# First stage of a four-layer hybrid: another token order of the input load, and VectorE for half of the projection's evictions

## What was changed

Input row `p + 128 j` goes to partition p, slot j, where it was row `32 p + j`. A turned group is then 512 consecutive tokens, and its signs are written to `xs` in one stretch of 1 KB per partition, where they were written with a step of 32 elements. VectorE evicts the two convolved halves of each chunk (bank m), and ScalarE the two gate halves; the semaphore `proj_out` is split in two. The two small copies of the mean move from VectorE to ScalarE. SyncE's loop over the images is unrolled.

```diff
-                        sp.dma_start(X[:], x_in[1:][b].rearrange("(p j) c -> p j c", j=T)).then_inc(x_loaded, 16)
+                        sp.dma_start(X[:], x_in[b + 1].rearrange("(j p) c -> p j c", j=T)).then_inc(x_loaded, 16)
                     for c in range(CH):
-                        sp.wait_ge(proj_out, START + b * 32 + c * 4 + 4)
+                        sp.wait_ge(z_made, START + b * 16 + c * 2 + 2)
...
-                sp.dma_start(X[:], x_in[0].rearrange("(p j) c -> p j c", j=T)).then_inc(x_loaded, 16)
-                with sp.Fori(0, 3) as b:
-                    batch(b, False)
-                batch(3, True)
+                sp.dma_start(X[:], x_in[0].rearrange("(j p) c -> p j c", j=T)).then_inc(x_loaded, 16)
+                for b in range(4):
+                    batch(b, b == 3)
...
                     for i in range(4 * CH):
                         c, m = i // 4, i % 4
                         if i >= 2:
-                            pe.wait_ge(proj_out, START + b * 32 + i - 1)
+                            pe.wait_ge((xp_made, z_made)[(i - 2) % 4 // 2], START + b * 16 + (i - 2) // 4 * 2 + i % 2 + 1)
...
                 with act.Fori(0, 4) as b:
+                    act.wait_ge(csum_mm, START + b + 1)
+                    nc.scalar.activation(csum[:], ps_sum[0:96, 0:1], ACT.Copy).then_inc(csum_out, 1)
+                    act.wait_ge(mean_mm, START + b + 1)
+                    nc.scalar.activation(negmean[:], ps_sum[0:96, 0:1], ACT.Copy).then_inc(mean_out, 1)
...
-                        out = xs[:].rearrange("c (p j) -> c j p", j=T)[:, 4 * g:4 * g + 4, :]
-                        nc.scalar.activation(out, psT[g % 2][:], ACT.Sign, bias=negmean[:]).then_inc(xs_made, 1)
+                        nc.scalar.activation(xs[:, g * 512:(g + 1) * 512], psT[g % 2][:].rearrange("c j p -> c (j p)"), ACT.Sign, bias=negmean[:]).then_inc(xs_made, 1)
                     for i in range(4 * CH):
                         c, m = i // 4, i % 4
-                        act.wait_ge(proj_mm, START + b * 32 + i + 1)
-                        if m < 2:
-                            if i < 2:
-
-                                act.wait_ge(v_made, START + b * 16)
-                            nc.scalar.activation(xp[:, m, c * 512:(c + 1) * 512], psX[i % 2][0:96, :], ACT.Identity,
-                                                 scale=s_in[:, m:m + 1], bias=b_in[:, m:m + 1]).then_inc(proj_out, 1)
-                        else:
-
+                        if m >= 2:
+                            act.wait_ge(proj_mm, START + b * 32 + i + 1)
                             act.wait_ge(z_stored[c % 2], START + b * 128 + c // 2 * 32)
                             nc.scalar.activation(zt[:, c % 2, m - 2, :], psX[i % 2][0:96, :], ACT.Silu,
-                                                 scale=s_in[:, m:m + 1], bias=b_in[:, m:m + 1]).then_inc(proj_out, 1)
+                                                 scale=s_in[:, m:m + 1], bias=b_in[:, m:m + 1]).then_inc(z_made, 1)
                         if m == 3:
                             if c == 0:
                                 act.wait_ge(conv_mm, START + b * 16)
-                            act.wait_ge(proj_out, START + b * 32 + c * 4 + 2)
+                            act.wait_ge(xp_made, START + b * 16 + c * 2 + 2)
...
                 with dve.Fori(0, 4) as b:
-                    dve.wait_ge(csum_mm, START + b + 1)
-                    nc.vector.tensor_copy(csum[:], ps_sum[0:96, 0:1]).then_inc(csum_out, 1)
-                    dve.wait_ge(mean_mm, START + b + 1)
-                    nc.vector.tensor_copy(negmean[:], ps_sum[0:96, 0:1]).then_inc(mean_out, 1)
+                    dve.wait_ge(t_made, START + b * 16)
+                    dve.wait_ge(v_made, START + b * 16)
+                    for i in range(2 * CH):
+                        c, m = i // 2, i % 2
+                        dve.wait_ge(proj_mm, START + b * 32 + c * 4 + m + 1)
+                        nc.vector.tensor_scalar(xp[:, m, c * 512:(c + 1) * 512], psX[m][0:96, :], s_in[:, m:m + 1], b_in[:, m:m + 1],
+                                                ALU.mult, ALU.add).then_inc(xp_made, 1)
```

More of the change, by code:

```diff
@@ L154, in conv_branch @@
         turned, xs_made = sem("turned"), sem("xs_made")
-        proj_mm, proj_out, t_made = sem("proj_mm"), sem("proj_out"), sem("t_made")
+        proj_mm, xp_made, z_made, t_made = sem("proj_mm"), sem("xp_made"), sem("z_made"), sem("t_made")
         z_stored, u_stored = [sem("z_stored0"), sem("z_stored1")], [sem("u_stored0"), sem("u_stored1")]
```

## The program it belongs to

```python
x = x + _L0_conv_ref(_gn(x), ...)      # _gn: groups of 3 channels; only the sign of (x - mean) is used

xz = bilinear(x, W_in, s_in, b_in)     # (sign(x) @ sign(W_in - mean).T) * s_in + b_in, 96 -> 384
xp, z = jnp.split(xz, 2, axis=-1)      # 192 convolved channels, 192 gate channels
t = bq_quad(xc + move0_b)              # sign; xc is xp with channels first
t = conv3x3(t, Wb) + conv_b + rp_b0    # 192 -> 192, signs of the weights, one scale a channel
t = where(t >= 0, t, prelu_a * t) + rp_b1 + xc
xconv = silu(t)                        # u; then its sign in four orders of the tokens
...                                    # the gate is silu(z), used at the end of the layer
```

## The kernel as it stood

| what | value |
|---|---|
| time, median of 3 | 14,786.2 us |
| profiled execution | 14,774.88 us, span 14,772.9 us |
| three sign copies (L331) at the end of the first image start | 184.47 us |
| second image: turns' evictions | 195.65 to 213.71 us |
| second image: evictions of xp begin, chunks 1, 2, 3 | 219.99, 224.08, 228.24 us (4.1 us a chunk) |
| four transposes of a group (L221) | 1.09 us |
| column sum (L212) of the second image | 180.08 to 186.28 us |
| DMA of 200 to 204 us | 0.99 busy, 332 GB/s |
| issue of the next load of X (L180), first and second image | 76.30 and 210.57 us |
| granted TensorE clock, 200 to 240 us and 120 to 160 us | 0.50 and 1.00 |
| pieces of 384 bytes elsewhere: x<-l1e_out, 768 KB, and l1e_x<-x, 1536 KB | 9.4 us and 19.0 us to landing |

### Its profile

The page is one execution under the profiler, slowest core; times in us unless marked ns, Lnnn a source line. Parts: engine busy times, 40 slices in busy tenths (PEclk is TensorE's granted clock), DMA queues, the critical chain, the costliest instruction groups (busy, mean ns, idle before and its releaser), DMA issues. The chain is left out here.

```text
span 14772.9 us, 150709 instructions
## 1 busy us (share of the span) xinstructions
PE 10947.0 (74%) x35368; PEld 5487.2 (37%) x35368; DVE 12177.3 (82%) x11196; ACT 6885.5 (47%) x8815; POOL 10832.3 (73%) x5784
## 2 busy tenths in 40 slices
PE   6637777777777777777677777777777777777967
PEld 3322222222222222225433333333333333457736
DVE  2339999999999999955699999999999999633367
ACT  6544444444444444444444544444444444422445
POOL 0019999999999999900599999999999999500600
PEclk7769999999999999967889999999999999875967
DMA  3337777877777777744466666666666666445341
GB/s 104 107 102 190 191 196 191 199 192 191 195 191 197 190 198 191 184 141 110 143 189 186 188 186 188 187 188 187 188 188 187 186 187 189 160 101 169 91 115 62
DMA packets 1052471, 2483.20 MB, mean 168 GB/s; under 512 B 290545, under 2 KB 389113, under 8 KB 1033793
## 3 DMA queue, kind: packets, MB, share of 16 engines
q1 hardware_dynamic: 1051585, 2473.51, 61.2%
HBM read 2234.26 MB, written 238.73 MB: 167 GB/s over the span
## 5 line engine op out<-in xcount | busy, mean ns | idle before, releaser
L791 POOL TENSOR_TENSOR l1s_p<-l1s_h,l1s_c 128x704 f32<-128x704 f32 x2304 | 3857.7, 1725 | 118.6 <-PE l1s_psY L630 111.9
L791 POOL TENSOR_TENSOR l0s_p<-l0s_h,l0s_c 128x1024 f32<-128x1024 f32 x1536 | 3582.0, 2354 | 66.7 <-PE l0s_psY L630 61.3
L630 PE MATMUL l1s_psY<-l1s_p,l1s_ident 128*128 128x512 f32 (+1 forms) x9216 | 3439.1, 508 | 121.0 <-DVE l1s_yacc L855 89.4
L630 PE MATMUL l0s_psY<-l0s_p,l0s_ident 128*128 128x512 f32 x6144 | 3194.6, 654 | 121.5 <-DVE l0s_yacc L855 110.0
L722 ACT ACTIVATE l1s_a<-l1s_dt,l1s_A 128x704 f32<-128x704 f32 x2304 | 1955.2, 849 | 2533.3 <-DVE l1s_h L844 2527.2
L722 ACT ACTIVATE l0s_a<-l0s_dt,l0s_A 128x1024 f32<-128x1024 f32 x1536 | 1713.3, 1116 | 2530.5 <-DVE l0s_h L844 2515.0
L630 PEld LDWEIGHTS l1s_psY<-l1s_p,l1s_ident 128*128 128x128 f32 x9216 | 1726.8, 207 | 1715.3 <-issue 1391.6
L844 DVE TENSOR_TENSOR_SCAN l0s_h<-l0s_a,l0s_h,l0s_b 128x1024 f32<-128x1024 f32 x936 | 2170.0, 2337 | 0.0
L844 DVE TENSOR_TENSOR_SCAN l1s_h<-l1s_a,l1s_h,l1s_b 128x704 f32<-128x704 f32 x1248 | 2061.2, 1670 | 0.0
L630 PEld LDWEIGHTS l0s_psY<-l0s_p,l0s_ident 128*128 128x128 f32 x6144 | 1260.7, 209 | 1548.2 <-issue 1254.2
L829 DVE TENSOR_TENSOR l1s_b<-l1s_du,l1s_psB 128x704 f32<-128x704 f32 x1872 | 1620.7, 866 | 197.1 <-PE l1s_psB L620 124.5
(11 more groups left out here) (311 smaller groups left out, 14765.4 us busy)
## 6 DMA issues: line engine op xcount, KB each, us to landing
l1s_c<-bc SPq DMA_DIRECT2D x2304, 352.0 KB, 3.8
l0s_c<-bc SPq DMA_DIRECT2D x3072, 256.0 KB, 4.3
l1s_brow<-bc SPq DMA_DIRECT2D x432, 352.0 KB, 4.9
l0s_brow<-bc SPq DMA_DIRECT2D x576, 256.0 KB, 5.3
signs<-l0a_sg SPq DMA_DIRECT2D x32, 768.0 KB, 9.7
l0b_S<-signs SPq DMA_DIRECT2D x16, 1536.0 KB, 11.6
a<-l2b_A SPq DMA_DIRECT2D x16, 1536.0 KB, 5.6
l2c_A<-a SPq DMA_DIRECT2D x32, 768.0 KB, 9.2
```

The lines of the kernel that those rows point to most:

```text
L630: mm = nc.tensor.matmul(psY[:, x:y], ident[:], p[:, n % PB, x:y], start=(n == 0), stop=(n == N - 1))
L791: nc.gpsimd.tensor_tensor(p[:, n % PB, :], h[:, n, :], c_[:, i % CB, :], ALU.mult).then_inc(p_made, 1)
```

## Expected

ScalarE was taken to pace the first stage's turns and projection, with one in-order queue taking back much of some 90 us. Image gains 7 + 6 + 6 + 17 = 36 off 14,786 gave 14,750 us, range 14,705 to 14,778.

## Timing with the edit

New time over old: 0.9979, so close to no change.

The changed kernel takes 14,748.8 us (median of 10 runs, 14,735.1 to 14,767.6); the kernel before took 14,784.3 us beside it. The ratio is 0.9979, with a 95% interval of 0.9969 to 0.9988: 35.5 us less. The interval stands for some 18 to 46 us, so the gain is clear of noise, but its size is known no better than that.

The account below looks back on a forecast made before the run.

Parts of the forecast that it names:

- a chunk at 3.0 us: Projection: with two gate and two sign evictions left to ScalarE, a chunk takes 3.0 us for 4.1, 9 us less.
- the gain without any hindrance: First stage, if nothing is taken back: 24 us an image, some 90 us in all.
- the single queue: One in-order queue carries all transfers, so chunk 0's gate store, due before chunk 2's eviction, waits behind sign stores and next load.
- image 3: Last image, with no load behind its sign stores: 17 us gained.
- The turns: Sign evictions written in order let TensorE set the pace at 1.09 us a group: about 9 us, 9 less.
- three 8.25 us copies: VectorE copies that the column sum no longer stands behind: about 6 us less for three images.
- image 0: First image: 7 us gained, after a first load some 6 us later.
- the gate store: ScalarE, ready for chunk 2 near 209 us, waits to about 225; the projection ends near 243 rather than 249.
- a later first load: Before image 0: the first load, in small pieces, comes some 6 us later.
- The next load: Behind the sign stores, 4,096 pieces of 384 bytes: 11 us for one load, where it had 10.1 with its queueing.
- Images 1 and 2: Middle images, where the gate eviction of chunk 2 waits behind sign stores and a load: 6 us gained each.
- The four terms: First-stage gains of the four images: 7 + 6 + 6 + 17 = 36 us.

## Review

### Why the prediction was right, and which of its steps were wrong

**The main cause.** The kernel is 35.5 us faster because its first stage ends 46.9 us earlier, and the unchanged later stages give about 10 us of that back (in the profiled executions, 36.6 us of gain remain). In the first stage the change takes away far more work than the end shows. Strided sign evictions went from 2.68 to 0.68 us each, the mean's 6 us wait behind VectorE's copies is gone, and a chunk of the projection takes 3.1 us for 4.1. For three of the four images much of this turns into a new wait: ScalarE's eviction of the gate in the third chunk stands 19.8, 19.6 and 13.8 us until the first gate store has landed, behind 6.3 MB of sign stores of the image before and, but for the last image, the next load. If nothing took the place of these 53.2 us, the stage would gain about 100 (an estimate, 46.9 and 53.2 added).

**Right: where the gain goes, and most of the rates.** The prediction put an eviction at 0.77 us and a chunk at 3.0 us, the gain without any hindrance at about 90 us, and said that the single queue would take most of it back in images 1 and 2 and some in image 3 (the images are counted from 0). The chunk was 3.1 us. The turns, which it gave 9 us an image at TensorE's pace, took 6.7. Its wording, "three 8.25 us copies", reads as 8.25 us each, where the three take 8.25 us together; the 6 us that it worked out from them is right all the same. Two partial undoings show where the gain goes. With the old row order put back in the changed kernel, image 0 alone was 11.7 us slower and the other three kept their time within 1.0 us. With the mean put back on VectorE, the second image's turns were evicted from 11.2 us after the first image's last sign copies began, not from 3.2 us, and still the whole stage ended only 1.7 us later: the wait had absorbed the rest.

**Right in place, half right in mechanism: the gate store.** The prediction put the wait down to the queue's order and gave it 16 us in images 1 and 2, from 209 to 225 us; it was 19.8 and 19.6. With the gate stores on a queue of their own, the waits fell from 53.2 to 23.7 us in all. The stores issued while the sign stores ran still took 10.1 us to land, against 2.2 us at the median in the kernel before. In the changed kernel the sign stores keep the DMA engines full (323 GB/s from 175 to 186 us, at a busy share of 1.00). The Trainium skill, "DMA: Bandwidth & Descriptors", section "Issuing engines are not separate DMA queues", states that DMAs started by different engines run on the same 16 DMA engines and interleave. This trace agrees with it, by the 10.1 us. The same section of the Trainium skill calls the time to issue a DMA usually small beside the DMA. Here it was 0.8 to 3.3 us a pair beside landings of 10.1 us, and it still counted, as ScalarE, which issued them, set the pace: the stage ended 2.5 us later, not earlier.

**Wrong: image 0.** The prediction gave it 7 us; it gained 19.1. Its terms of 18 us for faster evictions and 6 us for a later first load leave 12, and it names no term for the other 5. The first load, in pieces of 384 bytes, was to start the stage some 6 us later; the sums began at 48.9 us for 47.9, 1 us later. The next load, put at 11 us, was issued at 66.7 us and landed in 8.6 us, and image 0 has no wait for a gate store at all. Loads of other stages, which queue behind other transfers, had been read as the price of small pieces.

**Wrong in size: image 3.** It was to gain 17 us and gained 12.3, since it waits 13.8 us for the gate store even with no load in between: the sign stores alone suffice. Images 1 and 2 were given 6 us each and gained 6.8 and 8.7. The four terms sum to 36 in the prediction and to 46.9 in the trace.

**Missing: the rest of the program.** The prediction held all later stages constant. The first of the two long selective scans was (it ends 47 us earlier). The stages between the scans took 7.5 us less, 933.2 us for 940.7. The second scan took 18.8 us more, 5,570.5 us for 5,551.7. That 14,750 us so nearly met 14,748.8 us is thus luck, two errors that cancel: 11 us too little in the first stage, and some 10 us lost elsewhere that was not foreseen. These are figures of one profiled execution each, and the interval of the measured gain, 18 to 46 us, only just leaves out the 46.9.

**What the second scan's loss is.** In these two executions 13.7 of the 18.8 us are in one small instruction of VectorE, which runs once in each of the scan's twelve passes. In all passes but the first it takes 2.5 to 8.9 us, and it always ends 0.05 us after an instruction of GpSimd; its sum went from 78.9 to 92.6 us. That it waits for a pause of GpSimd is read from these times and was not tested. The end of the first stage does not set the scan's length. With the mean's copies back on VectorE the first stage was as good as in the changed kernel (its last sign copies start at 542.2 us for 540.5), and the kernel still took 14,791.2 us, with a second scan of 5,614.4 us. There VectorE had 26 idle gaps of over 2 us in the scan, 70.4 us together, for 4 and 10.5 us in the changed kernel. Two activations of one column added to that kernel's one-time setup brought it to 14,757.3 us, with no run in common, and the scan to 5,584.1 us. Three such copies added to VectorE in the changed kernel lengthened the scan by 23 us in the trace, but the ratio of its time to the kernel before is 0.9981 for 0.9979, too close to tell apart. These additions do no work in the scan; they move where the engines' later instructions stand, and the first stage's tiles and end by a little. So two idle instructions changed that kernel by some 30 us. The place of the code is the likeliest reason. That late instruction fetches are how it acts is argued from packets of the instruction queues near the gaps, and is not shown.

### What to carry to other kernels

Before counting the gain of a faster producer, follow the buffer that it fills next: if its release is a store behind megabytes of other stores, the gain turns into a wait, and undoing one part of the change alone tells which part still counts. When a difference of a few tens of microseconds in 14,800 is judged, read each stage's length in both traces, and if an untouched loop has moved, shift the code with a few idle instructions before believing or rejecting the change. Look there also for short instructions with long records: the time can be another engine's. A second queue helps a store little when the DMA engines are full, and issuing from the engine that sets the pace costs it time.

### What was not expected of the hardware

- Two activations of one column, run once, changed the whole kernel by 34 us (14,791.2 to 14,757.3 us), almost as much as the change under study.
- A VectorE instruction over 64 columns took 0.195 us the first time and 2.5 to 8.9 us the other eleven, each time ending 0.05 us after an instruction of GpSimd.
- A load of 1.5 MB in pieces of 384 bytes landed in 8.6 us when nothing stood before it, for 6.4 us in pieces of 12 KB. The trace shows it in 1,024 packets of 1,536 bytes, four pieces each, and not in 4,096.
- With the strided signs gone, TensorE was busy 8.03 of 9 us around the turns (166 to 175 us) and its granted clock was 0.62 of the full 2.4 GHz there, and 0.74 from 59 to 68 us; in the kernel before it was 0.50, the 1.2 GHz level, through the turns, with TensorE busy 8.87 of 21 us.
